# Products of a chunk in a graph network: the added terms of all tiles first, the products with the weight behind them

## The chip, the cores and the metric

The kernel runs on one core of one Trainium2 chip, as one program. The metric is the device time of one execution in microseconds (us). A run of the kernel before takes 2716.4 us (median of three).

## What is computed

Four graph layers stand one behind the other on 3125 nodes of 128 features and 103125 edges sorted by their target; behind each layer its result is added to `x` and a layer norm is taken. Cut to what matters here:

```python
x = layernorm(x + L0(x))   # encoder, then two graph convolutions: segment_sum(norm * (h @ W)[row], col) + b
x = layernorm(x + L1(x))   # feat @ W_self.T + b_self + (weighted mean of neighbours) @ W_neigh.T
# L2: five layers, each
hx  = h @ weights[l]
msg = norm * (hx[src] + ea_full @ edge_ws[l].T + edge_bs[l])
h   = segment_sum(msg, dst) + biases[l]          # relu but for the last
x = layernorm(x + h)
x = layernorm(x + L3(x))   # segment_sum((x @ W)[src] * (edge_attr @ edge_w), dst) + b
```

Since a sum over edges and a product with a weight may change places, the kernel first spreads the rows over the graph and then multiplies by the weight; what the biases and the edge attributes add to a node is a second, small product: one row (a bias with a scale for each node) or 53 rows (`AUG`, sums of edge attributes for each node, with `WEDGE`).

## The kernel before, in words

The nodes are 25 tiles of 128, and the tiles go in seven chunks: six of four tiles and one of one tile. A stage is one pass over the seven chunks. The stages in order are `enc`, `gcn1`, `gcn2` (first layer), `self` and `neigh` (second), `edge0` to `edge4` (third) and `last` (the weight of the fourth); behind them 101 units of edges are gathered and summed.

Each chunk of a graph stage is two steps of TensorE. `spread(k)` multiplies the rows of all nodes, split in three bf16 parts, with the adjacency matrix `A8` (fp8): 25 x 3 matmuls of 512 columns into a PSUM bank (53 columns for the chunk of one tile). ScalarE copies that bank to `PTc` (L1187, `move`). `product(k)` then makes the chunk's output in another bank, one 128 x 128 column block for each tile: the tile's rows from `PTc` with the weight `W` (L1554, 128 rows of contraction, f32), and an added term: in `gcn1` and `gcn2` one row, `sq_row` with the bias (L1559); in `self` one row, ones with the bias (L1556); in `edge0` to `edge4` 53 rows, `AUG` with `WEDGE` (L1561). `last` has no added term, and `neigh` has its own function (L1727). Each f32 matmul of the program is two passes on TensorE, so each has two weight loads and two matmuls in the trace. ScalarE (L1206) or VectorE (L823, L928) takes the bank when the last matmul of the product has raised `z_ready`.

The order on TensorE is written out by hand: `product(k-1)` stands behind `spread(k)`, and the product of a stage's last chunk inside the first spread of the next stage (in `edge0` all products stand inside a spread). In `self` there is no spread: eight groups of matmuls that count pairs (L1679, 64 rows), a turn of a chunk (four f32 transposes, L1572) and a product follow each other. In `gcn2` the spreads hold small look-ups (L1582) whose operand VectorE makes (L834) from rows that SyncE's queue loads (L457); in `edge0` they hold small matmuls on edge attributes (L1594) whose operand comes from VectorE and ScalarE by turns (L976 to L989).

At its head `product` waits for the copy in `PTc`, for the bank to be taken, and in `edge0` for `AUG`. The change leaves these waits where they are.

Of the kernel before, what the change touches and what calls it, by code (L numbers as in the profile page):

```python
# [25 lines left out]
P = 128  # L26
# [90 lines left out]
def quick_program(nc, a, out, verdict, sems):  # L117
    with ExitStack() as ctx:
        def sb(name, shape, dt=F32):
            return ctx.enter_context(nc.sbuf_tensor("quick_" + name, shape, dt))  # L120
# [8 lines left out]
        ident, ones, iota = (const[:, i * P:(i + 1) * P] for i in range(3))  # L129
# [4 lines left out]
        PTc = sb("PTc", [P, 2, CH * P])  # L134
        W = sb("W", [P, 11, P])
        WEDGE = sb("WEDGE", [KA, 5, P])
# [70 lines left out]
        bias = big[0:1, 11800:11800 + 4 * P].rearrange("p (r f) -> p r f", r=4)  # L207

        sq_row = big[0:1, 4500:4500 + NP]
# [4 lines left out]
        AUG = big[0:KA, 0:NP]  # L214
# [134 lines left out]
        slot = [(k - first_item["edge0"] if k >= first_item["edge0"] else place[k]) % 2 for k, it in enumerate(items)]  # L349
# [5 lines left out]
        def z_taken(k):  # L355

            who = items[k][3]
            return {"act": z_free_act, "dve": z_free_dve}[who], sum(i[3] == who for i in items[:k + 1])

        def before(k):  # L360

            return max((i for i in range(k) if slot[i] == slot[k]), default=None)
# [8 lines left out]
        def z_bank(k):  # L371
            return ps[:, 2 + slot[k], :]
# [1122 lines left out]
        def _(pe):  # L1495
            mm = pe.matmul
# [11 lines left out]
            for i in range(BLOCKS):  # L1508
                pe.wait_ge(past_ready, i + 1)
                for j in range(NT):  # L1510
                    ins = mm(ps[:, 0, j:j + 1], past[:, i % 3, j * P:(j + 1) * P], ones_b[0:NU, :],
                             start=False, stop=False, skip_group_check=True)
                ins.then_inc(past_used, 1)

            for a_i in (1, 0):
                pe.wait_ge(pos_ready, 2 - a_i)
                by_tile = pos_f[:, a_i, :].rearrange("p (c t) -> p t c", t=U)
                for t in range(U):
                    ins = pe.transpose(ps[:, 4 + 2 * a_i + t // 4, (t % 4) * P:(t % 4) * P + NU], by_tile[:, t, :],
                                       ident[0:NU, 0:NU])  # L1520
# [13 lines left out]
            def product(k):  # L1534

                st, c, w, _ = items[k]
                pe.wait_ge(pt_ready, k + 1)
                if before(k) is not None:
                    pe.wait_ge(*z_taken(before(k)))
                if st == "edge0":  # L1540
                    pe.wait_ge(aug_rows, 64)
                    pe.wait_ge(aug_ready, min(place[k] + 2, 7))
                if st == "enc":
                    mm(z_bank(k)[:, 0:w * P], W[:, 0, :], PTc[:, slot[k], 0:w * P], start=True, stop=True).then_inc(z_ready, 1)
                    return
                for i in range(w):
                    to = z_bank(k)[:, i * P:(i + 1) * P]
                    rows_in = PTc[:, slot[k], i * P:(i + 1) * P]
                    nodes = slice((c + i) * P, (c + i + 1) * P)
                    wi = {"gcn1": 1, "gcn2": 2, "neigh": 3, "self": 10, "last": 9}.get(st)  # L1550
                    if wi is None:
                        wi = 4 + int(st[4:])
                    alone = st in ("neigh", "last")
                    ins = mm(to, rows_in, W[:, wi, :], start=True, stop=alone)  # L1554
                    if st == "self":
                        ins = mm(to, ones[0:1, :], bias[:, 3, :], start=False, stop=True)  # L1556
                    elif st in ("gcn1", "gcn2"):

                        ins = mm(to, sq_row[:, nodes], bias[:, wi, :], start=False, stop=True)  # L1559
                    elif not alone:  # L1560
                        ins = mm(to, AUG[:, nodes], WEDGE[:, wi - 4, :], start=False, stop=True)  # L1561
                ins.then_inc(z_ready, 1)

            def buffers_free(k):
# [61 lines left out]
            def stage(st, fill):  # L1626
                ks = range(first_item[st], first_item[st] + item_count[st])
                for k in ks:
                    fill(k)
                    if k > ks[0]:  # L1630
                        product(k - 1)
                product(ks[-1])
# [23 lines left out]
            for m in range(10):  # L1656
                half, k = m // 5, m % 5
# [4 lines left out]
                for q in range(8 * half, min(8 * half + 8, PAIRS)):  # L1662
                    ins = pe.transpose(psb[:, 4 + m % 4, (q % 8) * P:(q % 8 + 1) * P],
                                       flat[:, k, 2 * q:2 * q + 2, :].rearrange("p j s -> p (j s)"), ident_b[:, :])
# [818 lines left out]
```

## Time and profile before

| what | value |
|---|---|
| runs of the kernel before | 2709.49, 2716.4, 2718.62 us |
| the profiled execution | 2721.43 us, its span 2719.4 us |
| mean granted TensorE clock of it | 0.893 |
| TensorE busy | 2435.8 us (90%) |
| VectorE, ScalarE, GpSimd busy | 1716.2, 759.1, 705.2 us |
| chain that ended last, by engine | PE 56%, DVE 15%, POOL 12%, issue 11% |

A granted clock of 1.0 is TensorE's level of 2.4 GHz, 0.5 that of 1.2 GHz; a mean between them is a share of time at each. PE is TensorE's matmul, PEld its weight load, DVE VectorE, ACT ScalarE, POOL GpSimd, SP SyncE. A matmul's record starts when its place in the row of matmuls has come and lasts until its last result is written, so records overlap; the pace is read from one start to the next. Stages of the profiled execution by their place in the span: `gcn1` from 311 us, `gcn2` from 434, `self` from 631, `neigh` to 1100, `edge0` to 1306, `edge1` to `last` to 1792, and the units of edges behind that to the end.

### The profile page before, as it was taken

Reading aid. Unit: us, or ns where it says so; the run is one execution under the profiler, and the core shown is the slowest. Engines: PE = TensorE matmul, PEld = TensorE weight load, DVE = VectorE, ACT = ScalarE, POOL = GpSimd, SP = SyncE. Lnnn points to the kernel's source line nnn. Section 1 sums busy time; section 2 is a strip of 40 time slices with the busy share of each in tenths; the row PEclk is TensorE's granted clock in tenths of the full one; section 3 lists DMA queues with packets and bytes.
Section 4 is the critical chain, followed back from the end, with each engine's and each line's share of the span. In section 5 each row is a group of like instructions: output and inputs, shape, how many; then the busy total and the mean of one; then the engine's idle time right before and its main releaser. Section 6 shows DMA issues by size and latency. Waiting matters only on the chain.

```text
span 2719.4 us, 73148 instructions
## 1 busy us (share of the span) xinstructions
PE 2435.8 (90%) x30307; PEld 1862.6 (68%) x30307; DVE 1716.2 (63%) x3020; ACT 759.1 (28%) x1777; POOL 705.2 (26%) x736
## 2 busy tenths in 40 slices
PE   4499899887988888799999999969999999999997
PEld 3488554446877777444554545559999899989996
DVE  8999646886888898777010101257766676767764
ACT  2355573004766676433220101020000000000000
POOL 3000000000000000000000000037777777777774
PEclk9555799995877788899999999989999999999998
DMA  5200002571000000111000000012222222222221
GB/s 152 51 0 0 16 1 69 171 138 33 4 4 4 4 4 4 33 38 31 2 1 0 1 1 1 8 47 60 60 60 61 60 63 60 64 65 59 64 61 47
DMA packets 98619, 108.75 MB, mean 40 GB/s; under 512 B 37503, under 2 KB 71460, under 8 KB 98136
## 3 DMA queue, kind: packets, MB, share of 16 engines
q1 hardware_dynamic: 74173, 54.13, 7.7%
q0 software_dynamic: 24224, 51.30, 7.3%
q8 instruction: 184, 3.01, 0.5%
q14 instruction: 38, 0.31, 0.0%
HBM read 99.60 MB, written 8.14 MB: 40 GB/s over the span
## 4 chain that ended last, share of the span: by engine, by line
PE 56%; DVE 15%; POOL 12%; issue 11%; DMA 2%; SPq 1%; DVEq 1%; ACT 1%; POOLq 0%; ACTq 0%
PE quick_ps L1616 23%; POOL quick_big L580 12%; PE quick_ps L1814 7%; PE quick_ps L1713 4%; PE quick_ps L1860 3%; PE quick_ps L1849 3%; PE quick_ps L1691 3%; PE quick_ps L1554 3%; PE quick_ps L1679 2%; DVE quick_hot_high L938 2%; PE quick_ps L1561 2%; DVE quick_hot_high L765 1%; SPq L396 1%; PE quick_ps L1594 1%; DMA quick_big<-quick_low 1%
## 5 line engine op out<-in xcount | busy, mean ns | idle before, releaser
L580 POOL DMA_INDIRECT quick_big<-quick_table,quick_idx x707 | 677.7, 959 | 1942.8 <-DMA quick_table<-quick_T 1724.1
L1616 PE MATMUL quick_ps<-quick_A,quick_T 128*128 128x512 fp8e4 (+1 forms) x2625 | 549.0, 360 | 10.3 <-DVE quick_T L809 10.3
L1814 PE MATMUL quick_ps<-quick_T,quick_A 128*128 128x128 bf16 x7575 | 476.7, 220 | 7.6 <-DVEq L1101 7.6
L1814 PEld LDWEIGHTS quick_ps<-quick_T,quick_A 128*128 128x128 bf16 x7575 | 453.5, 99 | 11.4 <-DVEq L1101 7.8
L1078 DVE TENSOR_TENSOR quick_A<-quick_ps,quick_node_id 128x640 bf16<-128x640 f32 x505 | 378.7, 817 | 32.7 <-PE quick_ps L1808 28.3
L1616 PEld LDWEIGHTS quick_ps<-quick_A,quick_T 128*128 128x128 bf16 x2625 | 218.4, 100 | 243.9 <-issue 26.3
L1849 PE MATMUL quick_ps<-quick_big 128*128 128x128 f32 x1616 | 228.9, 285 | 28.4 <-DVE quick_big L1122 27.4
L1122 DVE TENSOR_TENSOR quick_big<-quick_big,quick_ps 128x512 f32<-128x512 f32 x202 | 138.9, 687 | 172.0 <-PE quick_ps L1849 163.4
L1679 PE MATMUL quick_ps<-quick_hot_high,quick_hot_low 64*128 64x25 bf16 x9600 | 158.6, 174 | 72.8 <-DVE quick_hot_high L938 48.0
L1849 PEld LDWEIGHTS quick_ps<-quick_big 128*128 128x128 f32 x1616 | 197.8, 193 | 37.3 <-DVE quick_big L1122 36.4
L1713 PE MATMUL quick_ps<-quick_big,quick_T 128*128 128x128 f32 x1250 | 211.6, 322 | 0.0
L1679 PEld LDWEIGHTS quick_ps<-quick_hot_high,quick_hot_low 64*128 64x128 bf16 x9600 | 139.1, 96 | 101.6 <-issue 73.1
L1860 PE MATMUL quick_ps<-quick_big 128*128 128x76 f32 x1616 | 204.5, 280 | 0.0
L1471 ACT COPY quick_big<-quick_ps 128x128 f32<-128x128 f32 x101 | 26.9, 266 | 631.4 <-PE quick_ps L1814 580.0
L1616 PE MATMUL quick_ps<-quick_A,quick_big 128*128 128x512 fp8e4 (+1 forms) x1050 | 201.5, 353 | 0.0
L1187 ACT COPY quick_PTc<-quick_ps 128x512 f32<-128x512 f32 (+1 forms) x70 | 37.9, 542 | 575.4 <-PE quick_ps L1616 567.4
L1860 PEld LDWEIGHTS quick_ps<-quick_big 128*128 128x128 f32 x1616 | 189.9, 193 | 6.6
L760 DVE TENSOR_TENSOR quick_hot_low<-quick_iota_b,quick_T 128x768 bf16<-128x768 bf16 x200 | 190.4, 952 | 0.0
L1713 PEld LDWEIGHTS quick_ps<-quick_big,quick_T 128*128 128x128 f32 x1250 | 180.2, 223 | 9.8 <-issue 5.5
L1296 ACT ACTIVATE quick_T<-quick_iota_b,quick_T 128x128 bf16<-128x128 bf16 x400 | 139.1, 397 | 138.1 <-PE quick_ps L1679 135.2
L1616 PEld LDWEIGHTS quick_ps<-quick_A,quick_big 128*128 128x128 bf16 x1050 | 91.2, 98 | 106.0 <-issue 1.6
L938 DVE TENSOR_TENSOR quick_hot_high<-quick_hot_high,quick_T 128x600 bf16<-128x600 bf16 x200 | 155.4, 777 | 0.0
(221 smaller groups left out, 2636.9 us busy)
## 6 DMA issues: line engine op xcount, KB each, us to landing
quick_big<-quick_low SPq DMA_DIRECT2D x101, 256.0 KB, 3.8
quick_big<-quick_table,quick_idx POOLq DMA_INDIRECT x707
quick_big<-in_edge_attr_dram SPq DMA_DIRECT2D x50, 128.0 KB
quick_big<-in_edge_attr_dram SPq DMA_DIRECT2D x100, 64.0 KB
quick_wlist<-quick_big SPq DMA_DIRECT2D x1, 2080.0 KB, 7.5
quick_T<-quick_wlist SPq DMA_DIRECT2D x1, 2080.0 KB, 12.5
quick_table<-quick_T SPq DMA_DIRECT2D x6, 256.0 KB, 2.3
out_dram<-quick_X SPq DMA_DIRECT2D x6, 256.0 KB
```

The lines of the kernel that those rows point to most:

```text
L580: pool.indirect_dma_start(out=out_of(r, t), out_offset=None, in_=table[:, :], in_offset=bass.IndirectOffsetOnAxis(ap=idx[:, r, t:t + 1], a ...
L760: return tt(hot_low[:, b, 0:n_c * P].rearrange("p (c l) -> p c l", c=n_c), iota_b[:, :].unsqueeze(1).broadcast_to([P, n_c, P]), wide(lists ...
L938: tt(hot_high[:, b, 1:4, :].rearrange("p k (c j) -> p k c j", c=CB), hot_high[:, b, 0:1, :].rearrange("p k (c j) -> p k c j", c=CB).broadc ...
L1078: ins = tt(hot_src[:, r, j:j + GT, :], ps[:, 5, 0:P].unsqueeze(1).broadcast_to([P, GT, P]), wide(node_id[:, j:j + GT], P), ALU.is_equal)
L1122: tt(sl, sl, ps[:, 7, :].rearrange("p (t f) -> p t f", t=4), ALU.mult).then_inc(msg_ready, 1)
L1296: ins = act.activation(squares[:, c * P:(c + 1) * P], iota_b[:, :], ACT.Square, bias=minus_low[:, bass.ds(m * ca + c, 1)])
L1616: ins = mm(p_bank(k)[:, 0:wide_n], parts[:, j, part, :], A8[:, j, c * P:c * P + wide_n], start=(j == 0 and part == 0), stop=(j == NT - 1 a ...
L1679: ins = mm(ps[:, 4 + 2 * g + h, at:at + NT], hot_low[sl, b, c * P:(c + 1) * P], hot_high[sl, b, part, c * NT:(c + 1) * NT], start=(n_p == ...
L1713: ins = mm(p_bank(k0 + par)[:, i * P:(i + 1) * P], T[:, j, :], AW[:, 2 * par + i, j, :], start=False, stop=False, skip_group_check=True)
L1814: ins = mm(ps[:, 6, 0:P], hot_src[:, r, j, :], T3[:, j, k, :], start=(j == 0 and k == 0), stop=(j == NT - 1 and k == 2))
L1849: ins = mm(ps[:, 7, t * P:(t + 1) * P], ea_t[:, r, :], EWB[:, 4 * h + t, :], start=True, stop=True)
L1860: ins = mm(ps[:, b % 2, bass.ds(col, WIN)], G[:, r, t, :], hot_d[:, r, t, :], start=False, stop=False, skip_group_check=True)
```

## The change

In `product`, each chunk's matmuls are issued in another order. Before, tile by tile: product with the weight, then the added term. After it, a first loop issues the added terms of all the chunk's tiles, and a second loop the products with the weight. The first added term of a chunk is the one that marks the PSUM bank as started (`start=i == 0`); all others, and the products, add to what the bank's columns hold or write where nothing was written since that mark. The last product raises `z_ready`. Number, shapes and operands of the matmuls are the same; the encoder, `neigh` and `last` keep their order. The general program, which runs only when the inputs don't fit this one, is untouched.

```diff
                 if st == "enc":
                     mm(z_bank(k)[:, 0:w * P], W[:, 0, :], PTc[:, slot[k], 0:w * P], start=True, stop=True).then_inc(z_ready, 1)
                     return
+                wi = {"gcn1": 1, "gcn2": 2, "neigh": 3, "self": 10, "last": 9}.get(st)
+                if wi is None:
+                    wi = 4 + int(st[4:])
+                alone = st in ("neigh", "last")
                 for i in range(w):
                     to = z_bank(k)[:, i * P:(i + 1) * P]
-                    rows_in = PTc[:, slot[k], i * P:(i + 1) * P]
                     nodes = slice((c + i) * P, (c + i + 1) * P)
-                    wi = {"gcn1": 1, "gcn2": 2, "neigh": 3, "self": 10, "last": 9}.get(st)
-                    if wi is None:
-                        wi = 4 + int(st[4:])
-                    alone = st in ("neigh", "last")
-                    ins = mm(to, rows_in, W[:, wi, :], start=True, stop=alone)
                     if st == "self":
-                        ins = mm(to, ones[0:1, :], bias[:, 3, :], start=False, stop=True)
+                        mm(to, ones[0:1, :], bias[:, 3, :], start=i == 0, stop=False, skip_group_check=True)
                     elif st in ("gcn1", "gcn2"):
-
-                        ins = mm(to, sq_row[:, nodes], bias[:, wi, :], start=False, stop=True)
+                        mm(to, sq_row[:, nodes], bias[:, wi, :], start=i == 0, stop=False, skip_group_check=True)
                     elif not alone:
-                        ins = mm(to, AUG[:, nodes], WEDGE[:, wi - 4, :], start=False, stop=True)
+                        mm(to, AUG[:, nodes], WEDGE[:, wi - 4, :], start=i == 0, stop=False,
+                           skip_group_check=True)
+                for i in range(w):
+                    ins = mm(z_bank(k)[:, i * P:(i + 1) * P], PTc[:, slot[k], i * P:(i + 1) * P], W[:, wi, :],
+                             start=alone, stop=True, skip_group_check=not alone)
                 ins.then_inc(z_ready, 1)
```

What stands on TensorE in `edge1`, behind the spread of the second chunk, first before the change (`quick_A` is the adjacency matrix, `quick_big` behind it the split rows; in the added term `quick_big` is `AUG`):

```order
L1616 MATMUL quick_ps<-quick_A,quick_big 128x512 x138
L1554 MATMUL quick_ps<-quick_W,quick_PTc 128x128
L1561 MATMUL quick_ps<-quick_WEDGE,quick_big 128x128
L1554 MATMUL quick_ps<-quick_W,quick_PTc 128x128
L1561 MATMUL quick_ps<-quick_WEDGE,quick_big 128x128
L1554 MATMUL quick_ps<-quick_W,quick_PTc 128x128
L1561 MATMUL quick_ps<-quick_WEDGE,quick_big 128x128
L1554 MATMUL quick_ps<-quick_W,quick_PTc 128x128
L1561 MATMUL quick_ps<-quick_WEDGE,quick_big 128x128
L1616 MATMUL quick_ps<-quick_A,quick_big 128x512 x75
```

and with the change (L1558 is the added term now, L1561 the product, L1617 the spread):

```order
L1617 MATMUL quick_ps<-quick_A,quick_big 128x512 x138
L1558 MATMUL quick_ps<-quick_WEDGE,quick_big 128x128 x4
L1561 MATMUL quick_ps<-quick_W,quick_PTc 128x128 x4
L1617 MATMUL quick_ps<-quick_A,quick_big 128x512 x75
```

The four added terms have moved ahead of the four products; what stands on either side is the same.

On TensorE in `self`, around the product of one chunk, before (`quick_const` in the added term is the row of ones, `quick_big` the bias):

```order
L1572 MATMUL quick_ps<-quick_const,quick_T 128x128 x4
L1554 MATMUL quick_ps<-quick_W,quick_PTc 128x128
L1556 MATMUL quick_ps<-quick_big,quick_const 128x128
L1554 MATMUL quick_ps<-quick_W,quick_PTc 128x128
L1556 MATMUL quick_ps<-quick_big,quick_const 128x128
L1554 MATMUL quick_ps<-quick_W,quick_PTc 128x128
L1556 MATMUL quick_ps<-quick_big,quick_const 128x128
L1554 MATMUL quick_ps<-quick_W,quick_PTc 128x128
L1556 MATMUL quick_ps<-quick_big,quick_const 128x128
L1679 MATMUL quick_ps<-quick_hot_high,quick_hot_low 128x25 x96
```

and with the change (L1554 is the added term there, L1573 the turn, L1680 the pair counts):

```order
L1573 MATMUL quick_ps<-quick_const,quick_T 128x128 x4
L1554 MATMUL quick_ps<-quick_big,quick_const 128x128 x4
L1561 MATMUL quick_ps<-quick_W,quick_PTc 128x128 x4
L1680 MATMUL quick_ps<-quick_hot_high,quick_hot_low 128x25 x96
```

Here too the four terms of one row come first and the products follow; the turn ahead and the group behind stay where they were.

## Rows read from the trace of the kernel before

**Rows 1.** Page, part 1: busy time, share of the span, instructions
```profile
PE 2435.8 (90%) x30307; PEld 1862.6 (68%) x30307; DVE 1716.2 (63%) x3020; ACT 759.1 (28%) x1777; POOL 705.2 (26%) x736
```

**Rows 2.** Windows, us of span: length, then busy us and instructions, then clock
```profile
341.20:420.60 79.40, 79.40 (x366) 39.26 (x365) 37.62 (x23) 63.90 (x60) 0.00 (x0) 0.98 0.00 1
...
638.10:682.80 44.70, 44.70 (x596) 33.76 (x594) 24.30 (x39) 19.76 (x49) 0.00 (x0) 0.50 0.01 2
...
1106.50:1306.50 200.00, 181.90 (x1448) 91.94 (x1448) 145.65 (x284) 73.58 (x174) 0.00 (x0) 0.94 0.11 32
...
1306.50:1792.40 485.90, 483.32 (x2564) 249.91 (x2563) 51.99 (x166) 74.82 (x194) 0.00 (x0) 1.00 0.01 4
```

**Rows 3.** Timeline of PE, a product in `edge1`: start us, us, instruction, count
```profile
1336.32 0.38 PE L1554 MATMUL quick_ps<-quick_W,quick_PTc 128*128 128x128 f32 x2
1336.63 0.48 PE L1561 MATMUL quick_ps<-quick_WEDGE,quick_big 53*128 53x128 f32 x2
1337.05 0.49 PE L1554 MATMUL quick_ps<-quick_W,quick_PTc 128*128 128x128 f32 x2
...
1339.55 1.04 PE L1616 MATMUL quick_ps<-quick_A,quick_big 128*128 128x512 fp8e4 x4
```

**Rows 4.** Timeline of PE, a product of `last` (no added term) and behind it
```profile
1736.75 1.05 PE L1554 MATMUL quick_ps<-quick_W,quick_PTc 128*128 128x128 f32 x8
1737.64 0.60 PE L1572 MATMUL quick_ps<-quick_const,quick_X 128*128 128x128 f32 x4
```

**Rows 5.** Timeline of PE in `neigh`: eight f32 passes between groups of 64 rows
```profile
1041.75 2.08 PE L1713 MATMUL quick_ps<-quick_big,quick_T 128*128 128x128 f32 x8
1043.75 0.83 PE L1679 MATMUL quick_ps<-quick_hot_high,quick_hot_low 64*128 64x25 bf16 x48
...
1049.58 1.16 PE L1713 MATMUL quick_ps<-quick_big,quick_T 128*128 128x128 f32 x8
1050.67 0.78 PE L1679 MATMUL quick_ps<-quick_hot_high,quick_hot_low 64*128 64x25 bf16 x48
```

**Rows 6.** Timeline of PE in `edge0`: six spread matmuls, then one of one row
```profile
1221.09 1.47 PE L1616 MATMUL quick_ps<-quick_A,quick_T 128*128 128x512 fp8e4 x6
1222.49 0.39 PE L1503 MATMUL quick_ps<-quick_zero_b 1*128 1x512 bf16 x1
```

**Rows 7.** Timeline of PE, a product in `self`
```profile
646.07 0.63 PE L1554 MATMUL quick_ps<-quick_W,quick_PTc 128*128 128x128 f32 x2
646.64 0.79 PE L1556 MATMUL quick_ps<-quick_big,quick_const 1*128 1x128 f32 x2
...
651.70 0.97 PE L1679 MATMUL quick_ps<-quick_hot_high,quick_hot_low 64*128 64x25 bf16 x59
```

**Rows 8.** Windows of two stretches right behind products, columns as rows 2
```profile
403.20:406.60 3.40, 3.40 (x10) 1.19 (x9) 0.00 (x0) 3.40 (x5) 0.00 (x0) 0.51 0.00 0
...
1300.90:1304.30 3.40, 3.40 (x10) 1.58 (x11) 0.28 (x1) 2.08 (x6) 0.00 (x0) 0.51 0.00 0
```

**Rows 9.** Waits of PE in `gcn2` and `edge0`: us in total, times, longest
```profile
PE quick_ps L1582 <- DVE quick_hot_low L834: 27.0, 41, 2.7
...
PE quick_ps L1594 <- DVE quick_big L989: 21.4, 28, 5.6
```

**Rows 10.** Timeline of DVE behind products in `gcn2` and `edge0`: idle before in brackets
```profile
516.66 0.49 DVE L834 TENSOR_SCALAR quick_hot_low<-quick_big,quick_const 128x1024 bf16<-128x1024 bf16 x1 [2.98 <-PE quick_ps L1582]
...
1215.03 0.43 DVE L976 TENSOR_TENSOR quick_big<-quick_big,quick_dis_e 128x256 f32<-128x256 f32 x1 [4.07 <-PE quick_ps L1594]
```

**Rows 11.** Timeline of all engines from `gcn2` to `self`, and in `self`
```profile
622.25 6.50 DVE L884 TENSOR_SCALAR quick_T<-quick_X,quick_mv,quick_sd 128x128 f32<-128x128 f32 x25
627.88 0.58 ACT L1286 ACTIVATE quick_T<-quick_T 128x416 f32<-128x416 bf16 x1 [6.01 <-DMA quick_T<-quick_wlist]
...
631.16 0.83 PE L1679 MATMUL quick_ps<-quick_hot_high,quick_hot_low 64*128 64x25 bf16 x48 [11.85 <-ACT quick_hot_low L1300]
...
647.64 0.78 DVE L938 TENSOR_TENSOR quick_hot_high<-quick_hot_high,quick_T 128x600 bf16<-128x600 bf16 x1
```

## The prediction, made before the changed kernel ran

> **What bounds the kernel now.** I read the page's busy times first: TensorE is busy 90% of the span, more than any other engine [rows 1]. That is a mean over stages, so I read the stages that hold the changed products by themselves. In `gcn1` and in the middle of `self` TensorE is busy all of the stretch, in `edge1` to `last` 483.3 of 485.9 us, in `edge0` 181.9 of 200 [rows 2]. So what a product takes there stands on the path that sets the end, unless a wait elsewhere swallows it; the two stages in which TensorE waits for VectorE are `gcn2` and `edge0` [rows 9], and I come back to them. Then I read one product closely. The reader is to see two paces. With the added terms between them, a matmul of two passes takes 0.42 us from its start to the next (1336.63 to 1337.05), 0.21 a pass, and the chunk of four 3.23 us [rows 3]. Without added terms, in `last`, the same eight passes with the weight follow each other in 0.89 us, 0.11 a pass [rows 4]. In both the granted clock is 1.0 [rows 2].
>
 Other places say the same: in `neigh`, eight passes of 128 rows with a change ahead and behind take 1.09 us at the upper clock (1049.58 to 1050.67) and 2.00 at the lower one [rows 5]; and six spread matmuls that are followed by one of a single row take 1.40 us to its start, 0.10 more than the six starts of 0.216 that their pace gives [rows 6]. A change thus costs about 0.42 - 0.22 = 0.20 us. Before, a product of four tiles has eight changes (seven inside, one where the spread resumes); after, two: one at entry, one between terms and products.
>
> The Trainium skill ("TensorE: Matmul & The Clock Gate", Part 3, on what overlaps) says that a weight load overlaps running matmuls only when its row group differs. Rows 3 and 4 show the reverse for these loads, and the measurement decides; what the rule would do is a rival below.
>
> **The change part by part.**
>
> *A chunk of four at the upper clock.* Two sets of eight passes, 2 x 1.09 [rows 5]. The entry from the spread costs 0.10 [rows 6], and the exit into the spread is no change of rows any more, which gives 0.10 back of the second set. So 2.18, against 3.23: a gain of 1.05 us. The terms of one row or 53 rows are not seen in a row of eight anywhere; bounds are the 0.11 a pass of 128 rows [rows 4] and the 0.21 of today [rows 3]. I take 0.11, since a pass streams the same 128 columns; at 0.21 the chunk would gain 0.3.
>
> *A chunk of one.* It has two changes before and two after, but the entry now is the one that loses cover: 0.1 us slower, seven times.
>
> *At the lower clock*, in `self`: 646.07 to 651.70 is 5.63 us; entering without a change, the first matmul took 0.57 where the next took 0.72 [rows 7], so the lost cover is 0.15. After: 2 x 2.00 [rows 5] + 0.15 = 4.15, a gain of 1.48.
>
> *Sum over the stages.* Each stage has six chunks of four.
> - `edge1` to `edge4`, TensorE busy throughout [rows 2]: 24 x 1.05 - 4 x 0.1 = 24.8.
> - `gcn1`: 6 x 1.05 - 0.1 = 6.2.
> - `self`: 6 x 1.48 = 8.9. The next group's operand from VectorE is there at 648.4 (647.64 + 0.78) [rows 11], the group starts at 651.70; 1.5 earlier is 650.2, still behind it. VectorE becomes the limit only past 3.3 us.
> - `gcn2`: five chunks at 1.05, and the last. Look-ups are paced by VectorE, but during a product VectorE sits idle 2.98 us for TensorE [rows 10] and goes on when TensorE reaches the next look-up, so the gain passes through up to 2.98. The last chunk's product feeds the norm (622.25 to 628.75); beside it a DMA lets ScalarE start at 627.88 [rows 11], and that one is triggered by the spread, not the product. So at most 0.9 of it counts. 5.25 + 0.9 - 0.1 = 6.1.
> - `edge0`: VectorE waits 4.07 us for TensorE across a product [rows 10], so here too the gain passes: 6 x 1.05 - 0.1 = 6.2. These products stand inside a spread, some behind a small matmul (L1594) or a wait, where the entry is uncovered today already and the change takes no cover away; that is up to 0.2 more gain each, and I take 7.0.
>
> Together 24.8 + 6.2 + 8.9 + 6.1 + 7.0 = 53.0 us. Number and kind of instructions, DMAs and waits are the same; the waits at the head of `product` still hold the added terms, too, so none of them runs earlier.
>
> *The clock.* In `gcn1`, `gcn2` and `edge0` the granted clock falls to 0.5 for 3.4 us right behind a product: seven times, the first at 403.2, the last at 1300.9 [rows 8]. In that stretch 10 matmuls started where the pace of 0.216 gives 16, a loss of 1.3 to 1.7 us each, about 10 in all. Behind the products of `edge1` to `edge4` it never falls (clock 1.00) [rows 2]. What TensorE did before a fall was 3.2 us of products with half of its time in changes; that stretch becomes 2.2 us with the passes dense. I expect most falls to go: 9 of the 10. Both bounds stay in the range: 0, and 10. In `gcn2` VectorE's 2.98 us just cover 1.05 + 1.7.
>
> Total 53.0 + 9 = 62.0. The profiled execution took 2721.4 (span 2719.4 and 2.0 around it), so 2659; it lies 5.0 above the median of the runs, 2716.4, so 2654 for a median.
>
> **The rivals.**
>
> *The falls of the clock stay.* For it: what sets the clock isn't seen in a row, and the terms of one row remain. Against: `edge1` to `edge4` run denser terms and have no fall. 53 us of gain: 2663.
>
> *`self` rises to the upper clock*, since its products get denser: the product then takes 2.2, and VectorE's 3.3 us of slack caps a chunk's gain: 6 x 1.8 = 11 more: 2643.
>
> *VectorE and the DMAs swallow the gain* of `gcn2` and `edge0`, and the clock's with it, since both engines wait for each other there [rows 9, 10]. For it: TensorE's waits of 27.0 and 21.4 us in these stages. Against: rows 10. Left are `gcn1`, `self` and `edge1` to `edge4`, 39.9, and two falls in `gcn1`, 3: 2674.
>
> *Passes of equal rows don't overlap in the product, and it gets slower.* The added terms' loads would stay uncovered as today, 0.21 a pass; then the entry loses 0.1 and the first product's second pass, covered today (0.31 instead of 0.42 in rows 3), 0.1 more: 0.2 x 42 + 0.3 x 6 = 10 us slower, 2726. It decides from 0.20 us a pass upward. This is what the rule of the Trainium skill ("TensorE: Matmul & The Clock Gate", Part 3) amounts to. Rows 4 and 5 speak against it for 128 rows.
>
> *The change doesn't do what it says*: loads of one or 53 rows are never covered, whatever stands ahead of them. Then the terms keep 0.21 and only the products gain: 0.3 x 42 + 0.4 x 6 = 15: 2701.
>
> **How the numbers follow.** Forecast 0.48; falls stay 0.15; `self` rises 0.13; swallowed 0.12; terms uncovered 0.07; no overlap, slower, 0.03; no difference that can be told 0.02. The likeliest gives 2654. Eight in ten: leaving out the last three cases (0.12) and the ends of the others, from 2640 (`self` rises, less the scatter of the runs, 2709 to 2719) to 2678 (swallowed, with the scatter). A measurement tells about 0.3%, 8 us, from no change: faster 0.95, same 0.02, slower 0.03.
>
> **What would show it.** Right: in the new trace a product's eight matmuls come as two sets of about 1.09 us with starts 0.11 apart, 2.2 us a chunk in `edge1` and 4.2 in `self`; VectorE's idle time behind the products shrinks by what TensorE gains; the stretches at 0.5 behind products of `gcn1`, `gcn2` and `edge0` are gone; everything behind 1792 us has the length it had, 927 us. Wrong: starts 0.21 apart among equal rows, new waits of TensorE in `gcn2` or `edge0` as long as the gain, or falls of the clock in `edge1` to `edge4`, each at 1.7 us.

## The result, and the profile after

The changed kernel takes 2641.18 us (median of four runs, 2640.30 to 2643.18); the kernel before took 2715.26 beside it. The ratio is 0.9726, 95% interval 0.9708 to 0.9745: 74 us faster, where 62 were forecast. The range of 2640 to 2678 holds the median by 1.2 us, and it reached down so far only for the rival in which `self` rises (2643). The profiled execution took 2641.62 us, its span 2639.5. The same kernel run once more (the last but one experiment) took 2644.55 beside 2710.15, 66 us less by the medians; its ratio of 0.9774, 0.9742 to 0.9807, means 52 to 70 us. So a forecast of 62 is at the low end of what was measured.

TensorE is busy 82.6 us less than in [rows 1], with the same number of instructions (page, parts 1 and 2):

```profile
PE 2353.2 (89%) x30307; PEld 1821.8 (69%) x30307; DVE 1715.4 (65%) x3020; ACT 757.7 (29%) x1777; POOL 704.7 (27%) x736
...
PEclk9555699996888888899999999989999999999998
```

A product in `edge1` (timeline of PE, columns as [rows 3]); the first row is the end of the spread, the last one its resumption:

```profile
1281.79 0.81 PE L1617 MATMUL quick_ps<-quick_A,quick_big 128*128 128x512 fp8e4 x3
1282.54 1.16 PE L1558 MATMUL quick_ps<-quick_WEDGE,quick_big 53*128 53x128 f32 x8
1283.62 1.16 PE L1561 MATMUL quick_ps<-quick_W,quick_PTc 128*128 128x128 f32 x8
1284.62 5.56 PE L1617 MATMUL quick_ps<-quick_A,quick_big 128*128 128x512 fp8e4 x25
```

From the first term to the spread it is 2.08 us, against 3.23 in [rows 3]. Three spread starts at 0.216 would bring the first term to 1282.44; it starts at 1282.54, so entering costs 0.10. The eight passes of 53 rows go in one group and take 1.08 us to the first product, a change of rows included; eight passes of 128 rows took 1.09 in [rows 5].

Products in `self`, which answer to [rows 7]:

```profile
619.68 2.07 PE L1554 MATMUL quick_ps<-quick_big,quick_const 1*128 1x128 f32 x8
621.69 2.08 PE L1561 MATMUL quick_ps<-quick_W,quick_PTc 128*128 128x128 f32 x8
623.69 1.47 PE L1680 MATMUL quick_ps<-quick_hot_high,quick_hot_low 64*128 64x25 bf16 x96
...
626.08 1.15 PE L1554 MATMUL quick_ps<-quick_big,quick_const 1*128 1x128 f32 x8
627.16 1.16 PE L1561 MATMUL quick_ps<-quick_W,quick_PTc 128*128 128x128 f32 x8
628.25 1.38 PE L1680 MATMUL quick_ps<-quick_hot_high,quick_hot_low 64*128 64x25 bf16 x96
```

The first takes 4.01 us at the lower clock (5.63 before), the second 2.17 at the upper one: inside `self` the clock rises, which it did not in the trace before. Windows over the stages (columns as [rows 2]; the clock is the third number from the end) show it, and that the falls of [rows 8] are gone from the spreads of `gcn2`, from `edge0` and from its border to `edge1` (the 0.99 there is the end, at 1080, of a low stretch that comes from `neigh`):

```profile
466.00:585.00 119.00, 95.96 (x1015) 50.00 (x1014) 106.70 (x280) 2.35 (x5) 0.00 (x0) 1.00 0.66 172
...
613.00:653.40 40.40, 35.11 (x972) 30.21 (x964) 36.53 (x60) 30.40 (x78) 0.00 (x0) 0.75 0.02 4
...
1076.00:1249.00 173.00, 162.78 (x1366) 81.98 (x1365) 135.78 (x266) 59.80 (x138) 0.00 (x0) 0.99 0.12 34
1249.00:1362.00 113.00, 113.00 (x629) 57.81 (x628) 7.96 (x13) 26.27 (x69) 0.00 (x0) 1.00 0.01 1
```

The table has the length of each stage in us, read on PE's timeline from the first instruction of a stage to the first of the next (first spread; first pair count for `self`; first row split for `neigh`). "rest" goes from the last product of `last` to the start of the last matmul; some 14 us of the span stand behind that. `edge2` and `edge3` are equal to 0.1 in every trace and stand once. The experiments follow in the order of their sections.

| trace | start | gcn1 | gcn2 | self | neigh | edge0 | edge1 | edge2, 3 each | edge4, last | rest |
|---|---|---|---|---|---|---|---|---|---|---|
| before | 306.8 | 127.1 | 197.2 | 60.1 | 408.4 | 182.8 | 120.4 | 119.3 | 131.4 | 912.0 |
| after | 305.1 | 116.8 | 190.7 | 40.8 | 402.8 | 173.5 | 112.9 | 112.9 | 125.0 | 912.1 |
| x1 before again | 307.5 | 127.2 | 195.8 | 60.1 | 400.6 | 180.8 | 119.3 | 119.3 | 131.4 | 912.4 |
| x4 edges only | 304.4 | 127.2 | 192.2 | 60.1 | 400.0 | 173.5 | 112.9 | 112.9 | 125.0 | 911.7 |
| x5 self only | 307.4 | 127.2 | 198.7 | 51.2 | 399.7 | 182.8 | 120.4 | 119.3 | 131.4 | 910.5 |
| x6 gcn only | 303.4 | 117.2 | 185.2 | 60.1 | 399.7 | 182.8 | 120.4 | 119.3 | 131.4 | 911.8 |
| x2 terms behind | 309.0 | 116.9 | 191.6 | 43.3 | 400.6 | 173.8 | 112.3 | 112.3 | 124.4 | 907.2 |
| x3 same rows | 305.8 | 128.5 | 195.4 | 60.1 | 406.6 | 173.2 | 110.2 | 110.2 | 122.3 | 911.0 |
| x7 roots late | 305.0 | 118.0 | 179.7 | 49.5 | 396.0 | 173.4 | 112.9 | 112.9 | 125.0 | 911.4 |
| x8 padded, late | 305.2 | 116.4 | 181.4 | 60.8 | 405.3 | 172.3 | 110.2 | 110.2 | 122.3 | 909.6 |
| x9 roots in neigh | 307.4 | 116.5 | 179.8 | 40.8 | 413.4 | 173.4 | 112.9 | 112.9 | 125.0 | 908.9 |
| x10 padded, in neigh | 305.0 | 116.7 | 179.1 | 46.6 | 417.4 | 172.9 | 110.2 | 110.2 | 122.3 | 913.3 |
| x11 after again | 304.9 | 117.4 | 188.7 | 40.5 | 398.9 | 173.4 | 112.9 | 112.9 | 125.0 | 911.7 |
| x12 compact roots | 305.2 | 117.0 | 179.6 | 48.8 | 406.1 | 172.4 | 110.2 | 110.2 | 122.3 | 910.5 |

(Between `neigh` and `edge0` stand 19.5 to 19.9 us in every trace.)

### The profile page after: what moved, and what is told of

It reads as the page before. It is cut to its first block, busy times and chain, and to the rows that moved or that the text cites. A ratio compares the mean times of both kernels' runs of the same rounds, so it can differ in the third digit from the quotient of the medians.

```text
span 2639.5 us, 73148 instructions
## 1 busy us (share of the span) xinstructions
PE 2353.2 (89%) x30307; PEld 1821.8 (69%) x30307; DVE 1715.4 (65%) x3020; ACT 757.7 (29%) x1777; POOL 704.7 (27%) x736
## 4 chain that ended last, share of the span: by engine, by line
PE 55%; DVE 14%; POOL 12%; issue 11%; DMA 3%; SPq 1%; ACT 1%; DVEq 1%; another core or an unknown queue 0%; POOLq 0%; ACTq 0%
PE quick_ps L1617 23%; POOL quick_big L580 12%; PE quick_ps L1815 8%; PE quick_ps L1714 4%; PE quick_ps L1861 4%; PE quick_ps L1850 4%; PE quick_ps L1692 4%; PE quick_ps L1680 3%; DVE quick_hot_high L938 2%; PE quick_ps L1561 2%; PE quick_ps L1558 1%; DVE quick_hot_high L765 1%; PE quick_ps L1595 1%; SPq L396 1%; DMA quick_big<-quick_low 1%
## 5 line engine op out<-in xcount | busy, mean ns | idle before, releaser
L1617 PE MATMUL quick_ps<-quick_A,quick_T 128*128 128x512 fp8e4 (+1 forms) x2625 | 537.1, 354 | 11.4 <-DVE quick_T L809 10.5
L1617 PEld LDWEIGHTS quick_ps<-quick_A,quick_T 128*128 128x128 bf16 x2625 | 216.2, 98 | 236.1 <-issue 17.2
L1680 PE MATMUL quick_ps<-quick_hot_high,quick_hot_low 64*128 64x25 bf16 x9600 | 158.0, 173 | 78.2 <-DVE quick_hot_high L938 65.5
L1850 PEld LDWEIGHTS quick_ps<-quick_big 128*128 128x128 f32 x1616 | 198.7, 194 | 35.9 <-DVE quick_big L1122 34.8
L1680 PEld LDWEIGHTS quick_ps<-quick_hot_high,quick_hot_low 64*128 64x128 bf16 x9600 | 138.6, 95 | 106.1 <-issue 74.9
L1617 PE MATMUL quick_ps<-quick_A,quick_big 128*128 128x512 fp8e4 (+1 forms) x1050 | 200.3, 351 | 0.0
L1296 ACT ACTIVATE quick_T<-quick_iota_b,quick_T 128x128 bf16<-128x128 bf16 x400 | 139.1, 397 | 112.9 <-PE quick_ps L1680 109.9
L1617 PEld LDWEIGHTS quick_ps<-quick_A,quick_big 128*128 128x128 bf16 x1050 | 92.1, 98 | 103.5
## 6 DMA issues: line engine op xcount, KB each, us to landing
quick_T<-quick_wlist SPq DMA_DIRECT2D x1, 2080.0 KB, 18.5
```

Of the source, the lines that this page charges most:

```text
L1296: ins = act.activation(squares[:, c * P:(c + 1) * P], iota_b[:, :], ACT.Square, bias=minus_low[:, bass.ds(m * ca + c, 1)])
L1617: ins = mm(p_bank(k)[:, 0:wide_n], parts[:, j, part, :], A8[:, j, c * P:c * P + wide_n], start=(j == 0 and part == 0), stop=(j == NT - 1 a ...
L1680: ins = mm(ps[:, 4 + 2 * g + h, at:at + NT], hot_low[sl, b, c * P:(c + 1) * P], hot_high[sl, b, part, c * NT:(c + 1) * NT], start=(n_p == ...
L1850: ins = mm(ps[:, 7, t * P:(t + 1) * P], ea_t[:, r, :], EWB[:, 4 * h + t, :], start=True, stop=True)
```

## Experiments: is it the change of rows?

**x1, the kernel before again**, for a second trace of it.

> The kernel before, unchanged, for a second trace of it. In the trace of the changed kernel two stages that the change does not touch are shorter: the start up to the first spread by 1.7 us (306.8 to 305.1) and neigh by 5.6 us (408.4 to 402.8). Theory 1: both are scatter between executions, and this trace gives a start within 304 to 309 us and a neigh within 402 to 409 us, with the stages of the change as in the first trace (gcn1 127.1, self 60.1, edge1 to edge4 490) within 0.5 us. Theory 2: neigh is shorter because of the change (the level of TensorE's clock at its start), and neigh is here again within 0.7 us of 408.4.

2710.00 us. `neigh` took 400.6 us where the first trace had 408.4. That is 1.4 below what I had put down for scatter, but nowhere near the 408.4 of the other theory. The stages that the change touches repeat within 0.2 us, but for `gcn2` (1.4), `edge0` (2.0) and `edge1` (1.1). In the last two it is the clock: the first trace has a fall in `edge0` and one at its border to `edge1`, and x1 has neither, as the window over its `edge0` and the start of `edge1` shows:

```profile
1115.00:1310.00 195.00, 184.83 (x1446) 92.11 (x1444) 135.04 (x267) 60.83 (x146) 0.00 (x0) 1.00 0.11 31
```

So the 5.6 us that `neigh` lost from before to after are scatter, and so is part of what the falls of the clock cost: of the seven behind products in the first trace, x1 has three (at 384.5, 425.5 and 572.2).

**x4, x5, x6: the new order in some stages only**, the old one in the others:

```diff
+                if st.startswith("edge"):        # x4;  x5: st == "self";  x6: st in ("gcn1", "gcn2")
                     for i in range(w): ...        # terms first, products behind
+                else:
+                    for i in range(w): ...        # tile by tile, as before
```

> The new order in edge0 to edge4 alone. If the stages add up, it keeps 9.3 us of edge0 and 26.7 us of edge1 to last: 36 us, some 2679 us, with gcn1, gcn2 and self as before (127, 197, 60 us). Rival: the falls of the clock in edge0 hang on what stands ahead of them, and edge0 gives 7: 2682.

> The new order in self alone. Theory: denser products raise TensorE's clock inside self by themselves; the stage from its first pair count to the first matmul of neigh takes 41 us instead of 60 (19 less), and the run 2696 us. Rival: in the changed kernel self only rose because the stages ahead of it left the clock in another state; alone it stays at the lower level, the products take 4.1 us, the stage 51 us, the run 2706. If neigh is shorter after a faster self, it shows here: 403 instead of 408 us.

> The new order in gcn1 and gcn2 alone. Theory: gcn1 gives 8.7 (10.4 less 1.7 of scatter) to 10.4 us; the spreads of gcn2 give 8.6 us, of which some 2 are lost again at the gate to self, where the load of the lists (2080 KB) lands after 18.5 us instead of 12.5 since it starts while two slow stores still run: 16 to 17 us in all, 2699 us, and self stays at 60 us with the lower clock. Rival: the loss at the gate is scatter of that load; then 18 to 19 us, 2697, with 12.5 us for the load.

Beside 2708.49 for the kernel before: x4 2677.81 (0.9889, 0.9873 to 0.9906), x5 2695.67 (0.9940, 0.9921 to 0.9960), x6 2688.94 (0.9927, 0.9908 to 0.9947). That is 30.7, 12.8 and 19.6 us, 63 together. The stages with the new order have the lengths of the changed kernel to 0.4 us, but for `gcn2` and `self`, and the others those of before, but for `gcn2` and `neigh`, which scatter: the stages gain independently. x4 gave 30.7 where 36 were expected; its edge stages are 36.0 us shorter than in the first trace, but 32.9 shorter than in x1. In x5 the clock stays at 0.50 in `self`, and the stage gains 8.9 us; yet its ten runs lie from 2679.83 to 2705.77, 26 us apart, and the profiled one took 2705.51. Window over `self` and a product there in x5:

```profile
634.00:685.00 51.00, 45.79 (x957) 39.28 (x950) 37.21 (x61) 30.61 (x78) 0.00 (x0) 0.50 0.01 3
...
646.93 2.07 PE L1555 MATMUL quick_ps<-quick_big,quick_const 1*128 1x128 f32 x8
648.94 2.08 PE L1562 MATMUL quick_ps<-quick_W,quick_PTc 128*128 128x128 f32 x8
650.94 1.47 PE L1698 MATMUL quick_ps<-quick_hot_high,quick_hot_low 64*128 64x25 bf16 x96
```

**x2: the products first, the added terms behind them**, which has as few changes of rows.

```diff
-                for i in range(w): ...            # added terms, the first with start
-                for i in range(w): ...            # products with the weight, stop
+                for i in range(w): ...            # products with the weight, the first with start
+                for i in range(w): ...            # added terms, stop
```

> The two loops of the changed product swapped: first the products of all tiles, then the added terms. Theory: only the number of changes between 128 rows and 53 or 1 counts, which is two for each chunk here as in the changed kernel; a chunk of edge1 takes 2.2 us and the run 2641 us within 0.3%. Rival: the order itself matters (terms must come first, for the clock or for who takes the bank): some stage keeps its old length, 2650 or more.

**x3: the old order, but no change of rows in `edge0` to `edge4`**: the 53-row operands are read as 128 rows, with zeros in the rows of `WEDGE` behind the 53rd.

```diff
-        WEDGE = sb("WEDGE", [KA, 5, P])
+        WEDGE_ALL = sb("WEDGE", [P, 5, P])         # zeros first, then filled as before
+        AUG_ALL = big[:, 0:NP]
...
-                        ins = mm(to, AUG[:, nodes], WEDGE[:, wi - 4, :], start=False, stop=True)
+                        ins = mm(to, AUG_ALL[:, nodes], WEDGE_ALL[:, wi - 4, :], start=False, stop=True)
```

> The order of the kernel before, tile by tile, but in edge0 to edge4 the added term contracts over 128 rows too (the rows beyond 53 of WEDGE are zero), so the count of rows never changes. Theory: the change of rows is what costs; the alternating passes follow each other at 0.11 us, a chunk of edge1 takes 1.8 us instead of 3.2, edge1 to last gives 24 x 1.44 + 1 = 36 us and edge0 some 10: 2669 us. Rival: alternating between two pairs of operands, or adding twice in a row to the same columns, is what costs: 0.21 us a pass as before, 2715 us.

Beside 2710.05: x2 2637.56 (0.9722, 0.9701 to 0.9743), x3 2658.55 (0.9802, 0.9784 to 0.9821). Which set comes first makes no difference that these runs can tell. A product of x3 in `edge1`, timeline of PE:

```profile
1319.76 2.75 PE L1619 MATMUL quick_ps<-quick_A,quick_big 128*128 128x512 fp8e4 x12
1322.35 0.39 PE L1557 MATMUL quick_ps<-quick_W,quick_PTc 128*128 128x128 f32 x2
1322.57 0.39 PE L1564 MATMUL quick_ps<-quick_WEDGE,quick_big 128*128 128x128 f32 x2
1322.79 0.39 PE L1557 MATMUL quick_ps<-quick_W,quick_PTc 128*128 128x128 f32 x2
1323.02 0.39 PE L1564 MATMUL quick_ps<-quick_WEDGE,quick_big 128*128 128x128 f32 x2
```

Product and term still take turns and still meet in the same columns of the bank, but a matmul goes in 0.22 us instead of 0.42. `edge2` takes 110.2 us, 9.1 less than before and 2.7 less than with the new order. So neither the turns, nor the change of operand, nor adding to the same columns costs the time: the change from 128 to 53 rows does, and it is gone here without any reordering. The chunk's eight matmuls take eight times 0.223, 1.78 us; from 3.23 that is 1.45 us for eight changes: 0.18 each. (The changes between 128 rows and one, in `gcn1`, `gcn2` and `self`, were not taken away like this.)

## Experiments: where `gcn2` lost its gain

In `gcn2` the first six spreads became 8.5 us shorter, but the way from the last matmul of the sixth to `self` grew from 26.0 to 28.0 us. Timeline of the changed kernel, of SP's queue and then of VectorE and PE (idle before, in brackets):

```profile
575.62 0.42 SPq L473 DMA_DIRECT2D quick_roots<-quick_deg  x1
576.09 3.53 SPq L475 DMA_DIRECT2D quick_roots<-quick_deg  x1
591.83 0.33 SPq L479 DMA_DIRECT2D quick_T<-quick_wlist  x1
...
598.90 6.50 DVE L884 TENSOR_SCALAR quick_T<-quick_X,quick_mv,quick_sd 128x128 f32<-128x128 f32 x25
610.38 0.37 DVE L765 TENSOR_TENSOR quick_hot_high<-quick_iota_b,quick_T 128x200 bf16<-128x200 bf16 x1 [4.98 <-DMA quick_T<-quick_wlist]
...
612.57 0.83 PE L1680 MATMUL quick_ps<-quick_hot_high,quick_hot_low 64*128 64x25 bf16 x48 [18.38 <-DVE quick_hot_high L938]
```

The norm ends at 605.40, but VectorE waits 4.98 us for the load of the lists; in [rows 11] the norm ended at 628.75, after that load had let ScalarE start. The load (2080 KB) took 18.5 us from issue to landing; before it had taken 12.5. Two stores that stand ahead of it on SP write the square roots of the degrees, 12.5 KB each, in pieces of 4 bytes, and take about 20 us. DMA issues, the load in after and the stores in before:

```profile
quick_T<-quick_wlist SPq DMA_DIRECT2D x1, 2080.0 KB, 18.5
```

```profile
quick_T<-quick_wlist SPq DMA_DIRECT2D x1, 2080.0 KB, 12.5
quick_roots<-quick_deg SPq DMA_DIRECT2D x2, 12.5 KB, 20.1
```

This is not new with the change. In x1, the kernel before, VectorE waited 6.78 us for the same load, which took 18.4 us:

```profile
628.29 0.37 DVE L765 TENSOR_TENSOR quick_hot_high<-quick_iota_b,quick_T 128x200 bf16<-128x200 bf16 x1 [6.78 <-DMA quick_T<-quick_wlist]
...
quick_T<-quick_wlist SPq DMA_DIRECT2D x1, 2080.0 KB, 18.4
```

Over the five traces with the old order in `gcn2` the load took 12.5 to 18.4 us and the way to `self` 24.2 to 28.8; over the four with the new order and the stores in the same place 13.9 to 20.3 and 22.9 to 29.8. So the growth from the first trace to the changed one lies within the scatter of this load. What the stores have to do with it, the next runs test.

**x7: the changed kernel with the stores behind the load**; **x8: the same with x3's padded rows**.

```diff
+            sp.wait_ge(p_ready, first_item["gcn2"] + item_count["gcn2"])
+            sp.dma_start(wlists[:, :, :], wlist_d[:, :, :]).then_inc(wl_in, 16)
             sp.wait_ge(set_up, SCALES)
             ...                                    # the two stores of the roots
-            sp.wait_ge(p_ready, first_item["gcn2"] + item_count["gcn2"])
-            sp.dma_start(wlists[:, :, :], wlist_d[:, :, :]).then_inc(wl_in, 16)
```

> The changed kernel with one edit on SyncE's queue: the two slow stores of 12.5 KB (L473 to L476) are issued behind the load of the lists instead of ahead of it. Theory: in the changed kernel the load landed after 18.5 us instead of 12.5 because these stores still ran; here it lands after 12.5 or less, VectorE's wait of 5.0 us for it at the gate to self goes, and the run takes 2636 to 2639 us. Rival: the load's time has another cause; it stays at 18 us and the run at 2641.

> The changed kernel with both: the stores behind the load, and in edge0 to edge4 added terms of 128 rows (zero beyond 53). Theory: no change of rows is left in these stages, a chunk of four takes 1.8 instead of 2.2 us (30 x 0.39 = 12) and a chunk of one 0.3 us less: 13 us less than with the stores alone, some 2624 us. Rival: the terms of 128 rows gain nothing over those of 53 in a row of eight: 2637.

Beside 2710.05: x7 2641.16 (0.9748, 0.9733 to 0.9763), x8 2634.82 (0.9710, 0.9688 to 0.9732). The load lands after 7.5 us and `gcn2` takes 179.7 us, 11 less: that part of the reading held. The total didn't move. PE at the head of `self` in x7:

```profile
612.51 0.18 PE L1680 MATMUL quick_ps<-quick_hot_high,quick_hot_low 64*128 64x25 bf16 x1 [1.09 <-issue]
613.38 0.30 PE L1680 MATMUL quick_ps<-quick_hot_high,quick_hot_low 64*128 64x25 bf16 x5 [0.69 <-issue]
617.32 0.24 PE L1680 MATMUL quick_ps<-quick_hot_high,quick_hot_low 64*128 64x25 bf16 x3 [3.65 <-issue]
```

PE waits for nothing that the profile shows ("issue"), 7.3 us in all, 10.7 in x8, while the stores run. x8's `edge1` to `edge4` have the lengths of x3, but in the profiled execution `self` lost what they gained: 3.4 us more of such waits than in x7, and the rest by a clock that stayed low longer. In medians x8 is 6 us under x7, where 13 were expected.

**x9: the load ahead as in x7, and the stores later still, inside `neigh`**, and **x10: the same with padded rows**.

```diff
             sp.wait_ge(set_up, SCALES)
+            sp.wait_ge(p_ready, first_item["neigh"] + 3)
             ...                                    # the two stores of the roots
```

> The changed kernel, with the two slow stores of the roots (12.5 KB each, some 20 us to land) given out on SP only when the third chunk of `neigh` has its products, so that they run neither beside the load of the lists nor beside the pair counts of `self`. My theory (the collision moves with the stores): the list load lands after 12.5 us or less as in the kernel before, `gcn2` takes about 180 us instead of 190.7, the second group of pair counts in `self` shows no PE wait put down to issue above 0.5 us (the variant with the stores behind the load had 3.65 us, the padded one 5.77 us), `self` takes 41 to 51 us, and nothing of it comes back in `neigh`: about 2630 us, 11 us under the changed kernel. Rival (PE's instruction fetch is slowed wherever the stores run): `neigh` shows 10 us of such stalls and grows from 400 to 410, and the time stays near 2641. Second rival (the stalls in `self` have nothing to do with the stores): they are there again, and `self` stays near 50 to 60 us.

> The kernel of the run beside it (stores inside `neigh`), with the 53-row operands of the edge stages padded with zeros to 128 rows, so that no matmul of an edge product changes the number of rows. Theory: each of edge1 to edge4 takes 110.2 us instead of 112.9 and edge0 about 172.3 instead of 173.5, as in the padded run before, 12 us together; with the stall in `self` gone with the stores, about 2618 to 2622 us, below both kernels. Rival: the stall in `self` (12 us in the padded run before) is there whatever SP does, and the time stays near 2635.

**x11: the changed kernel again**, beside them.

> The changed kernel unaltered, for a second trace beside these. If the clock in `self` goes one way or the other from one execution to the next, as the ten runs with `self` alone changed suggest (26 us apart), then this trace may show 41 us (clock up for part of it) or about 51 us (low all through); the stage lengths of gcn1 116.8, gcn2 190.7, edge1 to edge3 112.9 are expected to repeat within 0.5 us, `neigh` within 396 to 408. The median stays 2637 to 2645.

Beside 2710.15: x9 2647.71 (0.9772, 0.9747 to 0.9797), x10 2637.07 (0.9725, 0.9696 to 0.9754), x11 2644.55 (0.9774, 0.9742 to 0.9807). My theory fell and its rival came true: `gcn2` and `self` are as I expected, 179.8 and 40.8, but `neigh` grew to 413.4 and 417.4. x9, SP's queue and PE in `neigh`, then PE's waits there:

```profile
736.33 0.37 SPq L477 DMA_DIRECT2D quick_roots<-quick_deg  x1
736.75 1.61 SPq L479 DMA_DIRECT2D quick_roots<-quick_deg  x1
...
747.03 1.01 PE L1681 MATMUL quick_ps<-quick_hot_high,quick_hot_low 64*128 64x25 bf16 x17 [4.23 <-issue]
753.01 0.66 PE L1681 MATMUL quick_ps<-quick_hot_high,quick_hot_low 64*128 64x25 bf16 x35 [4.97 <-issue]
...
PE quick_ps L1681 <- issue: 23.4, 11, 5.0
```

In the changed kernel such idle time in `neigh` is 8.6 us; here it is 23.4 (19.8 in x10). Of the new part 9.9 us stand where the stores run, from 742 to 758, and 5.9 behind them, at 763 and 790. What the DMA engines did in x9 from 736 to 760 us (busy tenths in 40 slices, then packets and the load of two queues), and one of these queues over the whole execution:

```profile
DMA  0067611122999999999999999999996340000000
...
q1 hardware_dynamic: 6432, 0.03, 99.5%
q8 instruction: 2, 0.03, 2.7%
...
q8 instruction: 184, 3.01, 0.5%
```

6432 packets that hold 0.03 MB keep the engines 90% busy or more for 12 us (742 to 754), and a queue named "instruction" moves two packets in the same time. Those two took 2.7% of what 16 engines have in 24 us, some 5 us each; over the whole execution the queue's 184 packets took 0.5%, about 1.1 us each. The Trainium skill ("Runtime: NRT & Kernel Launch", Instruction fetch mechanics) says that an engine gets its next block of instructions by a DMA queue of its own while it runs the current one; the profile's instruction queue agrees with it, and a block that queues behind those packets would give these stalls. That the stall is such a late block is inferred; that the stores bring it is shown by the two places, in `self` and in `neigh`, and by the next run.

**x12: x8 with whole runs in the stores.** VectorE turns the two 128 x 25 blocks in squares of 32; eight stores of 4 KB, pieces of 128 bytes, stand where x8 has the two.

```diff
+            for r in range(2):
+                link(v.transpose(root_t[:, r, :], root_in[:, r, :]), r == 1)
...
-            sp.dma_start(roots_d[1:2, :].rearrange("o (j p) -> p (o j)", p=P), deg[:, SQ2, :], ...)
-            sp.dma_start(roots_d[2:3, :].rearrange("o (j p) -> p (o j)", p=P), deg[:, DIS2, :], ...)
+            for r in range(2):
+                wide = roots_w[r:r + 1, :].rearrange("o (j b p) -> (o b) j p", b=4, p=32)
+                for b in range(4):
+                    sp.dma_start(wide[b, :, :], root_t[32 * b:32 * b + 32, r, :]).then_inc(row_in, 16)
```

> The padded variant with the roots' stores behind the list load, but the two stores made of whole runs: VectorE turns the two 128x25 blocks in squares of 32 ahead of them, and they go out as 256 pieces of 128 bytes instead of 6400 of 4 bytes, at the place where they stalled PE in `self` (12 us) and, given out later, in `neigh` (13 to 17 us). What three placements left open: whether it is the slow stores themselves that hold up PE's instructions, or the place on SP. Theory (the 4-byte pieces do it): the stores land within 3 us, `gcn2` takes about 180 us (190.7 in the changed kernel), `self` 41 to 51 us with no idle put down to issue above 1 us, `neigh` 396 to 408 us, edge1 to edge3 110.2 us: about 2618 to 2624 us, below all kernels so far. Rival (any later store costs it, or the stalls are PE's own): 10 us of issue stalls remain in `self` or `neigh` and the time is 2634 to 2641 as in the padded runs before.

2620.42 us beside 2713.16 (0.9652, 0.9630 to 0.9675): faster than both kernels, 21 us under the changed one. DMA issues of x12, and PE's waits from 600 to 655 us:

```profile
quick_T<-quick_wlist SPq DMA_DIRECT2D x1, 2080.0 KB, 7.6
...
quick_roots_w<-quick_root_t SPq DMA_DIRECT2D x8, 4.0 KB, 6.1
...
PE quick_ps L1691 <- DVE quick_hot_high L949: 17.4, 5, 12.2
```

No wait put down to issue is left in `self`, and 8.5 us of it in `neigh`, as in the changed kernel. `gcn2` is 179.6, `edge1` to `edge3` 110.2. The stores took 6.1 us, not the 3 I had put down. `self` took 48.8 us at a mean clock near 0.57, so even here it wasn't at its shortest.

## Why the prediction came out right, step by step

*The price of a change of rows* (0.20 us at the upper clock) and its count held. x3 shows it alone at 0.18. The chunk in `edge1` went from 3.23 to 2.08 with 0.10 at the entry, which is the 2.18 I summed. The value I had chosen for the terms, 0.11 a pass, was right, and so the rivals "no overlap" and "terms uncovered" are out: eight passes of one row take 1.08 us at the upper clock (626.08 to 627.16), of 53 rows 1.08, of 128 rows 1.00 to 1.09. The Trainium skill ("TensorE: Matmul & The Clock Gate", Part 3), by which only loads of another row group overlap, does not describe these loads here: equal rows follow each other 0.11 us apart, a change costs 0.2.

*The sum*, with 1.3 us for each fall of the clock (the 9 us of the forecast over seven falls), against before less after of the two profiled executions, and against a second pair, x1 less x11:

| term | forecast | before less after | x1 less x11 |
|---|---|---|---|
| `edge1` to `edge4` | 24.8 | 26.7, of it 1.1 the end of the fall at 1300.9 | 25.6 |
| `gcn1`, two falls | 8.8 | 10.3 | 9.8 |
| `edge0`, two falls | 9.6 | 9.3 | 7.4, no falls in x1 |
| `gcn2`, three falls | 10.0 | 6.5 | 7.1, one fall in x1 |
| `self` | 8.9 | 19.3 | 19.6 |
| all | 62.1 | 72.1 | 69.5 |

The other stages took 7.3 us less in the first pair, 5.6 of it in `neigh`; x1 shows that as scatter.

*The clock* behind the products went as forecast in the first pair: none of the seven falls is left. What stays is a low stretch at the border of `gcn1` and `gcn2`, where PE waits for VectorE: 6.9 us from 430.5 before, 3.4 us from 421.1 after. The row around it has the mean 0.55:

```profile
420.80:424.60 3.80, 2.75 (x7) 0.95 (x8) 3.54 (x8) 3.75 (x8) 0.00 (x0) 0.55 0.00 0
```

But the 9 us I gave to it were read from one trace. In `edge0` with the old order the first trace, x5 and x6 have two falls and x1 none; no trace with the new order has one there.

*`self` was mis-sized.* The step that failed is "at the lower clock": I priced the chunk at 4.15 all through and gave the rise a chance of 0.13. At the lower clock a chunk took 4.01, and in x5 the stage gained just the 8.9; but in after the clock rose for part of the stage and gave 10.4 more. That is close to the 11 of the rival, and its trigger, the new order of the product, is what the traces bear out; its working is not: the clock is 0.75 over the stage, not 1, and behind the first pair counts TensorE waited for VectorE only 4.4 us, so VectorE caps little of the gain. Five traces with the old order in `self` all took 60.1 us, with the clock low from end to end; of the nine with the new one all but x5 show a rise inside the stage, and the seven in which no stall of issue lies there took 40.5 to 51.2. So the rise needs the new order in `self` (x6, with the new order only ahead of it, has none), and it comes at another moment each time. With the new order in `self` alone no trace shows it; the 26 us between the runs of x5 only suggest it. What sets the moment isn't settled by these runs.

*`gcn2` was mis-sized the other way.* Its first six spreads gave 8.5 us. The step that failed is the gate to `self`: I wrote that the DMA there is triggered by the spread and let it keep its duration, so that up to 0.9 of the last product would count and all the rest pass. The duration isn't constant: in the nine traces with the 4-byte stores ahead of it, the load took 12.5 to 20.3 us, in the five without 7.4 to 7.6. In the first pair it took 6.0 us longer after than before, and 5.0 of it became a wait of VectorE. That the change itself lengthens the load is not shown, since x1 has 18.4 without it. Over all traces with these stores `gcn2` takes 195.9 us in the old order and 189.1 in the new one: 6.8 less, where 10.0 were forecast.

The two errors, 10 too little and 4 too much, and 3 us in the other terms leave the total 10 above the forecast in the first pair of traces; in medians it is 12, and 4 in x11's. That the median still lies in the range is owed to the rival "`self` rises", which came true in part and whose time, 2643, is nearer to 2641.18 than the forecast's 2654.

## What to carry to other kernels

Order matmuls so that their number of rows changes seldom, or pad the small operand with zeros to the rows of its neighbours: no cost of padding shows in these traces, and it beat the reordering by 2.7 us a stage in `edge1` to `edge3`, in `edge0` by about 1. Where a stage ends at a transfer, read from issue to landing, in more than one trace, and look at what stands ahead of it on the queue before letting a gain pass through. A small store made of 4-byte pieces is not small: moving it only moves its cost, and it has to be given whole runs.

## What the runs showed of the hardware

I had not expected that 25 KB of stores could hold up TensorE. Issued ahead of a list load of 2 MB they brought it from 7.5 us to 12.5 to 20.3; in `self` they brought 7 to 11 us of issue stalls, in `neigh` 11 to 15 (19.8 and 23.4 less 8.6); in pieces of 128 bytes, nothing that shows. And the same instruction order in `self` ran at a mean clock of 0.50 in one execution (x5) and 0.75 in others (after, x11), 10 us apart; a single trace of such a stage isn't enough to size it.
